# A graph layer on one core: four moves in the written order of its steps

## The chip, the cores and the metric

The kernel runs on one core of one Trainium2 chip. The metric is the device time of one execution in microseconds; the median of three runs of the kernel before is 872.19 us (871.98 to 873.78). Engines are named as in the profile: PE is TensorE, DVE is VectorE, ACT is ScalarE, POOL is GpSimd, SP is SyncE. All times inside the program are microseconds from the start of the profiled span.

## The reference, cut to what matters

There are 3125 nodes with 256 values each and 50000 weighted edges sorted by destination.

```python
xn = layernorm(x)
gnn = xn @ w_self.T + segment_sum(edge_w[:, None] * xn[src], dst) @ w_neigh.T
gnn = gnn / max(norm(gnn), 1e-12)                     # row by row
Q, K, v = elu(xn @ Wq) + 1, elu(xn @ Wk) + 1, (xn @ Wv) / L
msg = (Q @ (K.T @ v)) / (Q . sum(K)) * L              # 8 heads, linear attention
msg = layernorm(msg @ Wm) * g1 + b1
h   = relu(concat(xn, msg) @ W1) @ W2
x   = x + gnn + xn + layernorm(h) * g2 + b2
xn2 = layernorm(x)
gates = top2 of softmax(relu(xn2 @ rw1 + rb1) @ rw2 + rb2), renormalised by a softmax
x   = x + sum over 6 experts of gate * (relu(relu(xn2 @ w1 + b1) @ w2 + b2) @ w3 + b3)
```

## The kernel before, in words

The nodes stand in 25 tiles of 125 rows. For the attention part 5 tiles make a group (5 groups, index g). For the experts the tiles make 7 slabs (4, 4, 4, 4, 3, 3 and 3 tiles, index s). Beside both runs the sum over the edges: 98 "quads" of 512 edges. POOL gathers the rows of a quad from DRAM with four indirect DMAs into a ring of 4 quads (L690), PE sums them with one-hot weights (L880), ACT copies the sums (L1067), PE spreads them over a window of 64 nodes (L769), and DVE adds the window to the accumulator (L1246). POOL may start the gathers of quad q only when PE is done with quad q-4.

All engines follow one list, ORDER, and each takes from it the steps that concern it, in that order. An engine that waits in a step holds back all its later steps. `planned` writes the list; `with_quads` puts the quads (step "G") between its steps by a running clock of estimated costs: a quad is placed where that clock has passed the estimated landing of its gathers (`landed`) by a slack. A "*" in the list is a place where a quad may stand.

The steps that the change and the prediction touch, in one group of the attention part:

- Q0 to Q3: the query product (L813 on PE, two activations L1020 and L1021 on ACT, colB L1329 on DVE). ACT has two buffers, so the third Q of a group waits until DVE has made colB of the first.
- A, T, M: per tile the attention product (L822; DVE L1335 to L1340), its transpose (L829; ACT L1028) and the product with Wm (L838; ACT L1031, DVE L1348).
- S: DVE normalises the five tiles (L1258 to L1352).
- N0 to N4: PE turns each normalised tile (L845), ACT scales it into colD (L1035). H of the group waits for N4.
- c: W1's upper half is split in a high and a low part, once: ACT writes w1x_hi (L1041, 128x1024), DVE w1x_lo (L1306).
- x: the same for the group's own columns, once a group (ACT L1049, DVE L1313).
- H0 to H7: the product with W1 (L760 with xg_hl and w1x, then L863 with colD), 375 columns for H0 to H3 and 250 for H4 to H7.
- P0 to P4: the product with W2, per tile (L870 on PE, rowC L1061 on ACT, L1348 on DVE). R: DVE normalises all five and adds them (L1358, L1364).

And in one slab of the experts:

- J (L897 on PE, L1071 and L1073 on ACT), L0 to L4 (DVE, L1384 to L1404), X (L904), r, l: the edge sum's products, the norms, the turned tiles, and the router.
- s0 to s3 on DVE with e0 and e1 on ACT: the gates (L1423 to L1457). s3 writes gate_pad; g turns it on PE (L925) into gates_col, which only B reads (L953, the experts' last bias).
- E(s, expert, layer, half): an expert's first or second layer, 6 products of 128x500 for each half (L760, ps_big; the high and whole parts on ACT L1098 and L1099; the low part is the step o on DVE, L1463). Y(s, expert, tile): the third layer (L760, ps_row), which DVE adds with its gate (L1471).

SP loads the experts' weights in order (L628). Expert 0's load waits for the last T (L615), expert 2's for the last H (L618). POOL splits each expert's three weights in a high and a low part, two splits behind the gathers of one quad (L705 and L707), from the quad SPLIT_AFTER on, and waits for the load there, in front of its next gathers.

Of the kernel before, what the change touches and what calls it, by code (L numbers as in the profile page):

```python
# [72 lines left out]
def gps_layer_kernel(nc, x, src, dst, edge_w, w_self_t, w_neigh_t, wq, wk, wv, wm, w1, w2, g1c, b1c, g2, b2,  # L73
# [63 lines left out]
    def planned():  # L137
# [3 lines left out]
        for n in range(NT):  # L141
            if n + 2 < NT:
                yield ("D", n + 2)
            yield ("K", n)
            if n >= 2:
                yield ("V", n - 2)
            if n % 2 and 1 <= n // 2 <= NG:
                yield ("z", n // 2 - 1)
            if n % 2 and NG < n // 2 <= 2 * NG:
                yield ("w", n // 2 - 1 - NG)  # L150
            yield ("*",)
# [6 lines left out]
        def of(text, front, back):  # L158
            for token in text.split():
                if token == "*":  # L160
                    yield ("*",)
                elif token[0] == "x":
                    yield ("x", front)
                elif token[0] in "HPR":
                    yield (token[0], back, int(token[1:] or 0))
                elif token[0] in "QATMSN":
                    yield (token[0], front, int(token[1:] or 0))
                else:
                    yield from slab_step(token, 0)

        yield from of("* Q2 Q3 * A0 A1 T0 A2 T1 M0 * A3 T2 M1 A4 T3 M2 * T4 M3 M4 * S", 0, None)
        yield ("c", 0)
        yield ("x", 0)
        yield from of("Q0 * Q1 Q2 * Q3", 1, None)
        yield from of("* N0 N1 N2 N3 N4", 0, None)
        for g in range(NG - 1):
            yield from of("H0 H1 * H2 H3 *" if g == 0 else "H0 Q0 H1 Q1 * Q2 H2 Q3 H3 *", g + 1, g)
            yield from of("A0 A1 T0 H4 A2 T1 M0 * A3 T2 M1 H5 A4 T3 M2 * T4 M3 H6 M4 * S H7 "
                          "P0 * P1 * N0 x P2 N1 P3 * N2 P4 N3 N4 R", g + 1, g)
        yield from of("H0 J0 H1 J1 * H2 J2 H3 J3 L0 H4 H5 L1 * H6 L2 H7 L3 P0 L4 P1 * X0 X1 P2 X2 X3 P3 r P4 R l s0 e0 *",  # L180
                      None, NG - 1)
        extra = {(0, 0): "J0 J1", (0, 1): "J2 J3", (1, 0): "L0", (1, 1): "L1", (2, 0): "L2", (2, 1): "L3",
                 (3, 0): "L4 X0 X1", (3, 1): "X2 X3", (4, 0): "r", (4, 1): "l", (5, 0): "s0 e0 s1", (5, 1): "s2 e1"}
        own = {(0, 0): "s3", (0, 1): "g", (2, 1): "B0 B1", (3, 1): "B2 B3"}
        first = {(0, 0): "s1 s2", (0, 1): "e1 s3 g"}
        for s in range(NS):
            for e in range(NX):
                for m in range(KC):
                    yield ("E", s, e, 0, m)
                if e or s:  # L190
                    s_, e_ = (s, e - 1) if e else (s - 1, NX - 1)
                    for m in range(KC):
                        yield ("o", s_, e_, 1, m)
                    yield from outputs(s_, e_, (s, e))
                else:
                    for m in range(KC):
                        yield ("o", s, e, 0, m)
                for at in range(2):
                    if at:
                        for m in range(KC):  # L200
                            yield ("E", s, e, 1, m)
                    yield ("*",)
                    if s + 1 < NS:
                        for token in extra.get((e, at), "").split():
                            yield from slab_step(token, s + 1)
                    for token in (first if s == 0 and e == 0 else own).get((e, at), "").split():
                        yield from slab_step(token, s)
        for m in range(KC):
            yield ("o", NS - 1, NX - 1, 1, m)
# [19 lines left out]
    def with_quads(split_after):  # L229
# [3 lines left out]
        def landed():  # L233
            done = 0
            for k in range(q):
                done += sum(1 for _ in range(2) if done < 3 * NX and k >= split_after[done // 3])
            return 43.0 + 5.05 * (q + 1) + 4.5 + 2.35 * done

        def due(slack):
            return q < NQ and t >= landed() + slack  # L240
# [1277 lines left out]
```

## Time and profile before

| | us |
|---|---|
| median of 3 runs | 872.19 |
| lowest, highest | 871.98, 873.78 |
| the profiled execution, its own time | 873.8 |
| its span | 872.0 |
| PE busy | 781.5 |
| DVE busy | 541.4 |
| POOL busy | 447.9 |
| ACT busy | 398.7 |

The profiled execution is the slowest of the three; 1.8 us of its time lie outside its span. A row of a timeline gives start, duration, engine, line, operation, what it writes and reads, and in brackets the idle time of the engine before it with what ended it. A row of the chain of work gives start, duration and what ran or was waited for; "issue" there is time in which the profile shows nothing that was waited for.

The program has these stages: the keys of all tiles up to 93 us, group 0 of the attention up to 127 us, then a group each 51.9 us, the last group's end mixed with slab 0 up to 372 us, slab 0 up to about 470 us, and six more slabs.

### The profile page before, as it was taken

To read this page: it belongs to the slowest core of one execution; us is meant where nothing else is said; L and a number is where in the kernel's file an instruction comes from. 1 tells how busy PE (TensorE), PEld (TensorE's weight loads), DVE (VectorE), ACT (ScalarE), POOL (GpSimd) and SP (SyncE) were. 2 spreads that over 40 slices of the span, in tenths; PEclk is the share of its full clock that TensorE was granted. 3 is DMA by queue.
4 is the path that set the end of the run, shared out by engine and by line. 5 is a ranking of instruction groups with operands and counts; after the bars stand their busy time and mean duration, and the time that the engine had idled before them with its cause. 6 is when DMAs were issued, how large, how long until landed. Compare 5 with 4: busy or idle time off the path is not lost.

```text
span 872.0 us, 14592 instructions
## 1 busy us (share of the span) xinstructions
PE 781.5 (90%) x4782; PEld 622.9 (71%) x4782; DVE 541.4 (62%) x1814; ACT 398.7 (46%) x920; POOL 447.9 (51%) x456
## 2 busy tenths in 40 slices
PE   2699879999999999967999989998999999998996
PEld 1487647767676677845777767776778788887886
DVE  6867652665647575784857485758475656557653
ACT  4366452433434343323444535453535556455553
POOL 5477765767777758588756577777710000000000
PEclk9999989999999999988999999999999999999999
DMA  8646532333333323632323333343311000000000
GB/s 217 191 121 228 151 91 63 101 89 105 99 102 105 100 76 109 184 100 79 96 76 99 117 99 96 115 133 101 100 37 35 1 14 30 1 19 1 11 9 18
DMA packets 41102, 76.73 MB, mean 88 GB/s; under 512 B 8307, under 2 KB 26399, under 8 KB 41028
## 3 DMA queue, kind: packets, MB, share of 16 engines
q0 software_dynamic: 18816, 51.41, 20.4%
q1 hardware_dynamic: 21864, 23.78, 9.1%
q8 instruction: 41, 0.67, 0.3%
q10 hardware_dynamic: 348, 0.60, 0.3%
q14 instruction: 33, 0.27, 0.1%
HBM read 66.16 MB, written 9.60 MB: 87 GB/s over the span
## 4 chain that ended last, share of the span: by engine, by line
PE 70%; DVE 17%; issue 5%; ACT 3%; DMA 2%; POOL 2%; DVEq 0%; SPq 0%; ACTq 0%
PE ps_big L760 21%; PE ps_row L760 12%; PE ps_agg L769 6%; PE ps_agg L880 6%; PE ps_big L863 5%; DVE h_hl L1463 4%; PE ps_row L870 3%; PE ps_tr L897 3%; PE ps_att L897 3%; PE ps_row L838 2%; PE ps_big L813 2%; PE ps_agg L760 2%; PE ps_att L822 2%; POOL msg L690 1%; DMA ew_raw<-in_ew 1%
## 5 line engine op out<-in xcount | busy, mean ns | idle before, releaser
L690 POOL DMA_INDIRECT msg<-xn_rows,srcT x392 | 390.8, 997 | 156.3 <-issue 108.9
L760 PE MATMUL ps_row<-ew_hl,h_hl 128*125 128x256 f32 x900 | 123.1, 290 | 17.7 <-DVE h_hl L1463 17.7
L1463 DVE TENSOR_TENSOR h_hl<-h_whole,h_hl 128x500 fp32r<-128x500 f32 (+1 forms) x168 | 100.5, 622 | 60.7 <-ACT h_whole L1099 49.3
L760 PEld LDWEIGHTS ps_row<-ew_hl,h_hl 128*125 128x125 f32 x900 | 113.9, 188 | 29.6 <-issue 26.0
L1098 ACT ACTIVATE h_hl<-ps_big,eb_sb 128x500 fp32r<-128x500 f32 (+1 forms) x146 | 93.8, 642 | 84.4 <-PE ps_big L760 79.2
L760 PE MATMUL ps_big<-h_hl,ew_hl 128*128 128x500 f32 (+1 forms) x504 | 112.5, 372 | 3.4 <-DVE h_hl L1463 3.4
L760 PEld LDWEIGHTS ps_big<-h_hl,ew_hl 128*128 128x128 f32 x504 | 89.5, 188 | 15.4 <-issue 5.5
L1099 ACT ACTIVATE h_whole<-ps_big,eb_sb 128x500 f32<-128x500 f32 (+1 forms) x146 | 92.8, 635 | 0.0
L760 PE MATMUL ps_big<-x_hl,ew_hl 128*128 128x500 f32 (+1 forms) x372 | 90.8, 393 | 0.3
L1471 DVE SCALAR_TENSOR_TENSOR resid<-ps_row,gates_all,resid 125x256 f32<-125x256 f32 x150 | 72.2, 482 | 28.9 <-PE ps_row L760 25.6
L1067 ACT COPY sums<-ps_agg 128x256 f32<-128x256 f32 x98 | 36.5, 373 | 112.5 <-PE ps_agg L769 111.8
L1246 DVE TENSOR_TENSOR accT<-accT,ps_agg 128x128 f32 x98 | 28.0, 286 | 93.0 <-PE ps_agg L769 90.4
L769 PEld LDWEIGHTS ps_agg<-spread_hot,sums 128*128 128x128 f32 x392 | 51.9, 192 | 40.8 <-issue 40.8
L760 PEld LDWEIGHTS ps_big<-x_hl,ew_hl 128*128 128x128 f32 x372 | 68.2, 194 | 13.9 <-ACT h_whole L1099 2.7
L880 PE MATMUL ps_agg<-msg,onehot 128*32 128x256 f32 x784 | 63.0, 393 | 9.0 <-DMA msg<-xn_rows,srcT 9.0
L769 PE MATMUL ps_agg<-spread_hot,sums 128*128 128x64 f32 x392 | 65.3, 290 | 0.4 <-DVE accT L1246 0.4
L863 PE MATMUL ps_big<-colD,w_sb 128*128 128x375 f32 (+1 forms) x160 | 49.9, 434 | 0.0
L760 PE MATMUL ps_big<-xg_hl,w1x_hi 128*128 128x376 f32 (+1 forms) x160 | 42.6, 354 | 7.4 <-issue 7.4
L870 PE MATMUL ps_row<-w_sb,hid 128*125 128x256 f32 x200 | 47.4, 380 | 0.0
L1055 ACT ACTIVATE hid<-ps_big 128x375 f32<-128x375 f32 (+1 forms) x40 | 17.2, 431 | 64.4 <-PE ps_big L863 64.4
L760 PE MATMUL ps_big<-wkv_hi,xk_hl 128*125 128x512 f32 x100 | 40.2, 444 | 5.0 <-DVE xk_hl L1133 5.0
L880 PEld LDWEIGHTS ps_agg<-msg,onehot 128*32 128x32 f32 x784 | 15.5, 108 | 37.0 <-issue 29.9
(250 smaller groups left out, 1238.6 us busy)
## 6 DMA issues: line engine op xcount, KB each, us to landing
msg<-xn_rows,srcT POOLq DMA_INDIRECT x392
ew_raw<-in_ew SPq DMA_DIRECT2D x18, 256.0 KB, 4.4
xn_columns<-xnT SPq DMA_DIRECT2D x5, 625.0 KB, 6.6
resid<-in_x SPq DMA_DIRECT2D x5, 560.0 KB
out_rows<-resid SPq DMA_DIRECT2D x4, 500.0 KB
xn_rows<-xn_rows SPq DMA_DIRECT2D x3, 560.0 KB
xn_slab<-xn_columns SPq DMA_DIRECT2D x3, 500.0 KB, 4.2
xn_slab<-xn_columns SPq DMA_DIRECT2D x3, 375.0 KB, 3.6
```

Of the source, the lines that this page charges most:

```text
L690: nc.gpsimd.indirect_dma_start(out=msg[:, place, :], out_offset=None, in_=xn_dram[:, :], in_offset=bass.IndirectOffsetOnAxis(ap=srcT[:, q ...
L760: last = nc.tensor.matmul(out, w, x, start=(k == 0), stop=(k == len(steps) - 1 and not more))
L769: last = nc.tensor.matmul(ps_agg[:, 1, k * WIN:(k + 1) * WIN], sums[:, k * 128:(k + 1) * 128], spread_hot[:, q % RQ, :], start=True, stop= ...
L863: last = nc.tensor.matmul(bank[:, 0:n * TR], w1_sb[:, KC + c, mine], colD[:, c, t0 * TR:(t0 + n) * TR], start=False, stop=(c == KC - 1))
L870: last = nc.tensor.matmul(bank[0:TR, 0:D], hid[:, c, k * TR:(k + 1) * TR], w2_sb[:, c, :], start=(c == 0), stop=(c == H1 - 1))
L880: last = nc.tensor.matmul(ps_agg[HOT * c:HOT * (c + 1), 0, 0:D], onehot[:, q % RQ, c, :], msg[:, (q % RQ) * QC + c, :], start=True, stop=True)
L897: last = nc.tensor.matmul(bank[0:TR, 0:D], col[:, c, :], w[:, c, :], start=(k == 0 and c == 0), stop=(k == 1 and c == KC - 1))
L1067: nc.scalar.copy(sums[:, :], ps_agg[:, 0, 0:D]).then_inc(s_part, 1)
L1098: nc.scalar.activation(hi[:, 0, m, 0:w], bank[:, 0:w], ACT.Relu, bias=bias)
L1099: nc.scalar.activation(whole[:, 1, m, 0:w], bank[:, 0:w], ACT.Relu, bias=bias).then_inc(s_ev["E"], 1)
L1463: nc.vector.tensor_tensor(out=hl[:, 1, m, 0:w], in0=whole[:, 1, m, 0:w], in1=hl[:, 0, m, 0:w].bitcast(F32), op=ALU.subtract).then_inc(lo, 1)
L1471: nc.vector.scalar_tensor_tensor(out=resid[:, n, :], in0=bank[0:TR, 0:D], scalar=gates_all[:, n, e:e + 1], in1=resid[:, n, :], op0=ALU.mul ...
```

## The change

Four edits, all of them of the order. First, in group 0, x stands behind K20 in the key stage and c between A4 and T3; both stood behind S. Second, in groups 1 to 4 the turned tiles N2 and N4 move one product forward, so that P4 stands behind N4. Third, the first slab's g stands one expert later. Fourth, `landed` adds 4 us to the estimate of a quad's landing once a weight split has been done, so that `with_quads` places the quads from there on later. SPLIT_AFTER changes with it from 46, 49, 52, 52, 52, 54 to 46, 48, 52, 52, 52, 53, which puts the two first splits of expert 1 behind quad 48 and not 49.

```diff
@@ planned
             if n >= 2:
                 yield ("V", n - 2)
+            if n == 20:
+                yield ("x", 0)
...
+                elif token == "c":
+                    yield ("c", 0)
...
-        yield from of("* Q2 Q3 * A0 A1 T0 A2 T1 M0 * A3 T2 M1 A4 T3 M2 * T4 M3 M4 * S", 0, None)
-        yield ("c", 0)
-        yield ("x", 0)
+        yield from of("* Q2 Q3 * A0 A1 T0 A2 T1 M0 * A3 T2 M1 A4 c T3 M2 * T4 M3 M4 * S", 0, None)
...
-                          "P0 * P1 * N0 x P2 N1 P3 * N2 P4 N3 N4 R", g + 1, g)
+                          "P0 * P1 * N0 x P2 N1 N2 P3 * N3 N4 P4 R", g + 1, g)
...
-        first = {(0, 0): "s1 s2", (0, 1): "e1 s3 g"}
+        first = {(0, 0): "s1 s2", (0, 1): "e1 s3", (1, 1): "g"}
...
-                    for token in (first if s == 0 and e == 0 else own).get((e, at), "").split():
+                    for token in (first if s == 0 and e < 2 else own).get((e, at), "").split():
@@ with_quads, landed
-            return 43.0 + 5.05 * (q + 1) + 4.5 + 2.35 * done
+            return 43.0 + 5.05 * (q + 1) + 4.5 + 2.35 * done + (4.0 if done else 0.0)
```

The changed file is two lines longer from here on: its L762 is L760 before, L847 is L845, and so on.

PE at the end of the first of the four groups, before: P3 (four products), a quad (L880, L769), N2, P4, N3, N4, and H0 of the next stretch (L760).

```order
L870 MATMUL ps_row<-w_sb,hid 125x256 x4
L880 MATMUL ps_agg<-msg,onehot 32x256 x4
L769 MATMUL ps_agg<-spread_hot,sums 128x64 x2
L845 MATMUL ps_tr<-ident,rowA 128x125 x2
L870 MATMUL ps_row<-w_sb,hid 125x256 x4
L845 MATMUL ps_att<-ident,rowA 128x125 x2
L845 MATMUL ps_tr<-ident,rowA 128x125 x2
L760 MATMUL ps_big<-xg_hl,w1x_hi 128x376 x2
```

And after, from N1 on:

```order
L847 MATMUL ps_att<-ident,rowA 128x125 x2
L847 MATMUL ps_tr<-ident,rowA 128x125 x2
L872 MATMUL ps_row<-w_sb,hid 125x256 x4
L882 MATMUL ps_agg<-msg,onehot 32x256 x4
L771 MATMUL ps_agg<-spread_hot,sums 128x64 x2
L847 MATMUL ps_att<-ident,rowA 128x125 x2
L847 MATMUL ps_tr<-ident,rowA 128x125 x2
L872 MATMUL ps_row<-w_sb,hid 125x256 x4
L762 MATMUL ps_big<-xg_hl,w1x_hi 128x376 x2
```

N2 now stands ahead of P3, and P4 between N4 and H0.

DVE at S of group 0, before: the tail of S (L70, L1352), c (L1306), x (L1313), and colB of the next group (L1329).

```order
L70 SCALAR_TENSOR_TENSOR rs_g<-rt_g,rs_g 125x5
L1352 TENSOR_SCALAR rowA<-rowA,mv_g,rs_g 125x256 x5
L1306 TENSOR_TENSOR w1x_lo<-w1x_raw,w1x_hi 128x1024
L1313 TENSOR_TENSOR xg_hl<-xnT,xg_hl 128x2x376
L1313 TENSOR_TENSOR xg_hl<-xnT,xg_hl 128x2x250
L1329 SCALAR_TENSOR_TENSOR colB<-el_e,el_r 128x375 x2
```

And after:

```order
L70 SCALAR_TENSOR_TENSOR rs_g<-rt_g,rs_g 125x5
L1354 TENSOR_SCALAR rowA<-rowA,mv_g,rs_g 125x256 x5
L1331 SCALAR_TENSOR_TENSOR colB<-el_e,el_r 128x375 x2
L1331 SCALAR_TENSOR_TENSOR colB<-el_e,el_r 128x250
```

The three operations between S and colB are gone from here.

PE in slab 0, before, from the last J of slab 1 on: J3 (L897), g (L925), E of expert 1 (ps_big), and Y of expert 0 (ps_row), with two quads in and behind it.

```order
L897 MATMUL ps_tr<-wn_sb,accT 125x256 x2
L925 MATMUL ps_att<-ident,gate_pad 18x125 x4
L760 MATMUL ps_big<-x_hl,ew_hl 128x500 x12
L760 MATMUL ps_row<-ew_hl,h_hl 125x256 x12
L880 MATMUL ps_agg<-msg,onehot 32x256 x4
L769 MATMUL ps_agg<-spread_hot,sums 128x64 x2
L760 MATMUL ps_row<-ew_hl,h_hl 125x256 x12
L880 MATMUL ps_agg<-msg,onehot 32x256 x4
L769 MATMUL ps_agg<-spread_hot,sums 128x64 x2
L760 MATMUL ps_big<-h_hl,ew_hl 128x500 x12
```

And after:

```order
L899 MATMUL ps_tr<-wn_sb,accT 125x256 x2
L882 MATMUL ps_agg<-msg,onehot 32x256 x4
L771 MATMUL ps_agg<-spread_hot,sums 128x64 x2
L762 MATMUL ps_big<-x_hl,ew_hl 128x500 x12
L762 MATMUL ps_row<-ew_hl,h_hl 125x256 x24
L882 MATMUL ps_agg<-msg,onehot 32x256 x4
L771 MATMUL ps_agg<-spread_hot,sums 128x64 x2
L762 MATMUL ps_big<-h_hl,ew_hl 128x500 x12
L927 MATMUL ps_att<-ident,gate_pad 18x125 x4
```

g has moved behind the second layer of expert 1. Up to Y of expert 0 both orders hold the quads up to 55; quads 56 and 57, then 58, stand one place later. In slabs 1 and 2 the quads stand at the same places with a number lower by one, and slab 3 holds three quads in place of two.

## Rows read from the trace of the kernel before

**Rows 1.** The page: busy time by engine, and PE's granted clock in 40 slices.

```profile
PE 781.5 (90%) x4782; PEld 622.9 (71%) x4782; DVE 541.4 (62%) x1814; ACT 398.7 (46%) x920; POOL 447.9 (51%) x456
...
PEclk9999989999999999988999999999999999999999
```

**Rows 2.** The page: the chain that ended last, share of the span by engine.

```profile
PE 70%; DVE 17%; issue 5%; ACT 3%; DMA 2%; POOL 2%; DVEq 0%; SPq 0%; ACTq 0%
```

**Rows 3.** Busy time in stretches: bounds, length, busy by engine, PE's clock, DMA.

```profile
370.00:430.00 60.00, 44.89 (x243) 34.59 (x242) 42.16 (x127) 20.77 (x45) 50.50 (x52) 0.89 0.31 90
```

**Rows 4.** Timeline of DVE, the end of S in group 0.

```profile
118.66 1.21 DVE L1306 TENSOR_TENSOR w1x_lo<-w1x_raw,w1x_hi 128x1024 fp32r<-128x1024 f32 x1
119.80 1.52 DVE L1313 TENSOR_TENSOR xg_hl<-xnT,xg_hl 128x752 fp32r<-128x752 f32 x2
121.24 0.99 DVE L1329 SCALAR_TENSOR_TENSOR colB<-el_e,el_r 128x375 f32<-128x375 f32 x2
```

**Rows 5.** Timeline of ACT behind it.

```profile
121.87 0.38 ACT L1020 ACTIVATE el_e<-ps_big 128x250 f32<-128x250 f32 x1 [4.39 <-DVE colB L1329]
```

**Rows 6.** Timeline of PE: the last key product, then H0 of group 0.

```profile
90.49 0.47 PE L760 MATMUL ps_big<-wkv_hi,xk_hl 128*125 128x512 f32 x1
...
127.37 0.97 PE L760 MATMUL ps_big<-xg_hl,w1x_hi 128*128 128x376 f32 x2 [1.05 <-issue]
```

**Rows 7.** Timeline of DVE: the last columns that the keys need.

```profile
89.94 0.40 DVE L1133 TENSOR_TENSOR xk_hl<-xnT,xk_hl 128x250 fp32r<-128x250 f32 x1
```

**Rows 8.** The chain of work, end of group 0.

```profile
173.85 1.58 issue
...
184.56 0.59 PE ps_agg L769 x4
```

**Rows 9.** Timeline of ACT: the copies of N3 and N4.

```profile
173.73 0.81 ACT L1035 ACTIVATE colD<-ps_att,b_sb,g_sb 128x125 f32<-128x125 f32 x2
174.42 0.81 ACT L1035 ACTIVATE colD<-ps_tr,b_sb,g_sb 128x125 f32<-128x125 f32 x2
```

**Rows 10.** Timeline of DVE behind R of group 0.

```profile
181.52 0.54 DVE L1329 SCALAR_TENSOR_TENSOR colB<-el_e,el_r 128x375 f32<-128x375 f32 x1
...
182.81 0.29 DVE L1246 TENSOR_TENSOR accT<-accT,ps_agg 128x128 f32 x1 [0.18 <-PE ps_agg L769]
```

**Rows 11.** The chain of work: gathers' landings and expert 2's load.

```profile
323.04 2.99 DMA msg<-xn_rows,srcT
...
357.46 0.59 SPq L603
...
359.26 5.37 DMA ew_raw<-in_ew
...
381.30 3.76 DMA msg<-xn_rows,srcT
```

**Rows 12.** Timeline of POOL: the wait for expert 2, quad 58's last gather.

```profile
364.68 0.61 POOL L705 CAST ew_hl<-ew_raw 128x512 fp32r<-128x512 f32 x1 [6.63 <-DMA ew_raw<-in_ew]
...
417.67 0.94 POOL L690 DMA_INDIRECT msg<-xn_rows,srcT  x1 [0.30 <-issue]
```

**Rows 13.** Timeline of PE, the waits from group 4's end through slab 0.

```profile
326.17 0.64 PE L880 MATMUL ps_agg<-msg,onehot 128*32 128x256 f32 x8 [0.76 <-DMA msg<-xn_rows,srcT]
...
375.41 1.03 PE L880 MATMUL ps_agg<-msg,onehot 128*32 128x256 f32 x8 [3.97 <-DMA msg<-xn_rows,srcT]
...
385.19 0.64 PE L880 MATMUL ps_agg<-msg,onehot 128*32 128x256 f32 x8 [4.22 <-DMA msg<-xn_rows,srcT]
...
404.96 0.99 PE L925 MATMUL ps_att<-ident,gate_pad 125*18 125x125 f32 x4 [6.00 <-DVEq L1457]
405.61 4.81 PE L760 MATMUL ps_big<-x_hl,ew_hl 128*128 128x500 f32 x12
...
422.29 3.19 PE L760 MATMUL ps_row<-ew_hl,h_hl 128*125 128x256 f32 x24 [0.92 <-DVE h_hl L1463]
...
429.78 2.98 PE L760 MATMUL ps_big<-x_hl,ew_hl 128*128 128x500 f32 x12
```

## The prediction

> **What bounds the kernel now.** I read the page's busy times first: PE is busy for 781.5 us of a span of 872.0 [rows 1], and the chain that ended last runs on PE for 70% and on DVE for 17% [rows 2]. So PE's own list sets the time, and a change of order can pay only where PE stands. PE's clock row has three low places, slices 6, 18 and 19 [rows 1], which is 109 to 131 us and 371 to 414 us. The next view is the table by stretches: from 370 to 430 us PE is busy for 44.9 of 60 us at a mean clock of 0.89, while POOL is busy for 50.5 [rows 3]. That is slab 0, the one place where PE loses much. Then I read the timelines around every wait of PE over 0.3 us. They show three kinds: the start of the first H of group 0 [rows 4 to 6], one wait of 1.58 us at the end of each of the first four groups [rows 8], and three waits of 3.97, 4.22 and 6.00 us in slab 0 [rows 13].
>
> **Group 0: c and x leave DVE's tail.** Behind S, DVE does c from 118.66 and x from 119.80, and comes to colB only at 121.24: 2.58 us [rows 4]. ACT has waited 4.39 us for that colB when it starts the third query tile at 121.87 [rows 5]; behind it on ACT stand the copies of N0 to N4, and behind those H0 on PE at 127.37 [rows 6]. With c and x gone colB starts at 118.66, the third query tile at 119.3, and H0 2.58 us earlier. What it costs elsewhere: c now stands on DVE between A4 and the statistics of M2, where DVE has idle time of 0.5 to 1.0 us between its operations, and its 1.21 us reach just to the next statistics; on ACT it delays T3's copy by half a microsecond, of which PE sees perhaps 0.2. x's 1.52 us on DVE fall into the key stage, where DVE has the last tile's low columns ready at 90.27 or so [rows 7] and PE takes them at 90.49 [rows 6]: slack 0.2 against a delay of some 0.7, so 0.5. Net 2.58 - 0.2 - 0.5 = 1.9. Bounds: 0 (both costs three times as large) and 2.6, with up to 2.7 more if the low clock in slice 6 goes too, which I don't count, since PE still stands for some 4 us there.
>
> **The W2 product behind the turned tiles.** Before, PE ends N4 at 173.85 and stands for 1.58 us [rows 8] until ACT has copied N3 and N4, two times about 0.7 us from 173.73 [rows 9]. After, N3 and N4 are turned 1.73 us earlier, ACT copies them from about 172.0 to 173.5 while PE is in P4, and H0 starts when PE is free, at 173.85, since the same instructions lie in front of it. That gains the 1.58, with 0.2 of room. What is late next is DVE: P4's statistics come 0.43 later, so R ends 0.43 later. Before, colB comes at 181.52 and the window of the quad there at 182.81 [rows 10]; after, colB comes at 181.95, the builds at 182.4 and the window's addition is done at about 183.3, while PE, 1.58 us early, wants to spread the next quad's sums at 184.56 - 1.58 = 182.98 [rows 8] and must have that window added. Stall 0.45. Net 1.13 for each of three groups, 3.4. The fourth end of a group has other work behind it (J in place of Q), so R hides there. But there two quads stand side by side in the new order, and the second waits for ACT's copy of the first: again 0.45. There too the 0.76 us that PE waits for quad 47 at 326.17 [rows 13] goes, as that quad now stands 13 us of PE's work later. Net 1.58 + 0.76 - 0.45 = 1.9. Bounds of all four: 0.5 each (2.0) and 7.1.
>
> Sum up to the last H: 1.9 + 3.4 + 1.9 = 7.2 us. POOL can follow: after 175 us it has waited for PE for about 5 us above its own pace, and it is a ring of quads ahead, 9 to 16 us from the end of a gather to PE's use of it.
>
> **Slab 0.** Here POOL is the clock. SP issues expert 2's load when the last H is done, at 357.46, the last part lands 5.37 us after 359.26 [rows 11], and POOL, which has waited 6.63 us for it [rows 12], then alternates gathers and splits until quad 58, whose last gather starts at 417.67 [rows 12]. None of this is touched but its start. So it comes 7.2 us earlier: 410.5. From the start of a quad's last gather to its landing it is 2.99 or 3.76 us [rows 11], say 3.3, so quad 58 can be used at 413.8. In the new order PE uses it right ahead of B0, B1 and the first E of expert 3: 413.8, plus 1.2 for the quad (0.59 for its second half [rows 8]) and 0.4 for the two B, makes 415.4. Before, that E starts at 429.78 [rows 13]. It is 14.4 us earlier, 7.2 more than at the last H.
>
> Is PE there in time? The three waits total 14.19 us [rows 13], and what stands in their place must be less by 7.2. Quad 53 lands (by 375.41 - 7.2) at 368.2, and now E of expert 0 stands ahead of it; quad 55 lands at about 387.0 and ends at 388.2, behind all four J. From there e0, s3 and two low parts on DVE take 4.3 to 6.8 us (the upper end is what s3 with e1 took before, up to 404.96), and the 2.9 us of E of expert 1 lie beside them, not behind. Y of expert 0 so starts at 392.5 to 395.0; then Y 3.2, quad 56 1.2, E 2.9, g 0.8, E 2.9, a wait for DVE of 0.9, Y 3.2, quad 57 1.2 and E 2.9 make 19.2 (E, Y and the wait from [rows 13]): PE is at quad 58 at 411.7 to 414.2, against a landing at 413.8. Both paths end together, so I take POOL's. Behind it DVE's L3 (2.5 us) waits for quad 58's window and delays the next low parts: 0.6 back.
>
> g's own move costs nothing: its 0.8 us stand on PE either way, and B, which alone needs it, comes an expert later. The late quads are not lost: slabs 1 and 2 hold as many at the same places, and the one left over (1.2 us) stands in slab 3, as it stood in slab 0 before. SPLIT_AFTER's first change needs expert 1's load one quad earlier: it is issued after N4, which is 1.7 us earlier than before against P4, so it lands as the splits are due; 0 to 0.5, taken at 0. Once the ring is full again (before, POOL waits for PE again from quad 64 on) POOL has room to follow.
>
> **The sum.** 7.2 + 7.2 - 0.6 = 13.8 us. Against the profiled execution's 873.8 that is 860.0; that execution stood 1.6 above the median, so 858.4 for the median of 872.19. For slab 0's term the ends are 0 (all three waits come back in other places) and 11; with the other bounds the gain runs from 4 to 20.
>
> **The rivals.**
> - The waits of slab 0 only change their place. For it: DVE is busy for 42.2 of the 60 us there [rows 3], and R of the last group, s0 and both chains of gates stand in one row on it, with POOL's splits beside them. Against it: before, PE had nothing in front of s3 to do, and now it has E. The gain is then the 7.2 up to the last H less 0.6: 865.6.
> - More than I forecast: the waits end on PE's path, the clock no longer falls (4.81 us for twelve products at 405.61 against 2.98 at 429.78 [rows 13]; 1.8 there, and up to 2.7 in group 0), and quad 58 lands in 3.0: gain near 18, so 854.
> - Slower: the clock. The row at 405.61 shows it: after 6.00 us without a product PE runs at the lower level, 1.2 GHz, and E takes 1.83 us longer [rows 13]. After the change PE has in slab 0 not three long waits but five or six (quad 53, the first low parts, quad 55, Y of expert 0, quad 58), each short of work behind it. If every group of products between 361 and 415 us ran at that level, eleven groups of twelve would cost 11 x 1.83 = 20 us and the four J some 5, which is 11 more than the gain: 883. It decides against the change from eight slow groups on. Against it: two of eleven such groups were slow before, and the waits now are shorter than 6.00.
> - It does not do what it says: the later quads block POOL's ring, its splits come later by what I gain, and E waits for them. Quad 51's gathers need quad 47 done, which PE now does at about 331 while POOL comes to them at about 343: 12 us of room. Time 872.
>
> The Trainium skill speaks against this change in "TensorE: Matmul & The Clock Gate", section "HAM oscillation — how this bites in real kernels": waits for data between short stretches of products drop the clock anew each time, so that every stretch starts at the lower level. By that rule the slower rival is the case. The trace agrees after the 6.00 us wait only; the E behind it is slow, and by 422 us PE is at its full clock.
>
> **How the numbers follow.** A difference under 0.2%, 1.7 us, can't be told from none. Forecast 0.56, with a range of its own of 855 to 862; waits moved 0.20; more 0.14; no change 0.05; slower 0.05. So faster is 0.90, same 0.05, slower 0.05. The range of 853.5 to 866 holds the forecast, the first rival and most of the second, and leaves out 0.2.
>
> **What would show it.** The first H0 about 1.9 us earlier, at 125.5; no "issue" of 1.58 us ahead of the four later ones, and a short wait for DVE's window in the second quad behind; ends of groups that are 1.1 us closer together. SP's load of expert 2 at 350.3. In slab 0 no wait at g, one of some 4 us ahead of Y of expert 0, and a wait for quad 58's gathers; the first E of expert 3 at 415.4. From there to the end the same distance as before, 444 us. The forecast is wrong if that E comes after 420 us, if PE waits at s3 as long as before, or if the distance to the end grows by more than 2 us.

## The result, and the profile after

The changed kernel took 860.35 us in the median of its first four runs (858.8 to 861.86), against 872.27 for the kernel before (four runs, 871.98 to 873.78): a ratio of 0.986, with a 95% interval of 0.984 to 0.988. Five further runs beside the variants below gave a median of 858.56 us and a ratio of 0.984 (0.982 to 0.987); the median of all nine is 858.8. The forecast was 858.4 in a range of 853.5 to 866. So the time was right. What follows also shows that two terms behind it were wrong and partly made each other good.

The page of the changed kernel, its rows that answer to [rows 1, 2]:

```profile
span 857.0 us, 14592 instructions
...
PE 778.6 (91%) x4782; PEld 621.4 (73%) x4782; DVE 541.5 (63%) x1814; ACT 398.2 (46%) x920; POOL 453.2 (53%) x456
...
PEclk9999989999999999979999999999999999999998
...
PE 64%; DVE 19%; POOL 6%; issue 5%; ACT 3%; DMA 2%; DVEq 0%; SPq 0%; ACTq 0%
```

The same instructions run, and PE is busy for nearly as long. POOL is busy 5.3 us longer, though it has the same work. The chain went from PE (70 to 64%) to DVE and POOL (2 to 6%): slab 0's limit is now in plain sight. Of the clock's two low places in slab 0 that of slice 19 is gone; slice 18 (364 to 386 us) stands at 0.7 where it stood at 0.8, and the last slice is new at 0.8.

**The start of group 0 and the ends of the groups.** PE's timeline, answering to [rows 6, 8] (columns: start, duration, engine, line, output and inputs, and in brackets the idle time ahead and what ended it):

```profile
123.45 0.96 PE L762 MATMUL ps_big<-xg_hl,w1x_hi 128*128 128x376 f32 x2 [1.05 <-issue]
...
179.21 0.63 PE L771 MATMUL ps_agg<-spread_hot,sums 128*128 128x64 f32 x4 [0.46 <-DVE accT L1248]
...
343.65 0.64 PE L882 MATMUL ps_agg<-msg,onehot 128*32 128x256 f32 x8 [0.56 <-issue]
```

H0 of group 0 starts at 123.45 in place of 127.37. The 1.58 us ahead of each later H0 are gone, and in the second quad behind stands the short wait that was forecast: 0.46 here, then 0.85 and 0.39 at the next two ends, and 0.56 at the two adjacent quads of the last one. The forecast was 0.45 for each.

**Slab 0.** PE's timeline, answering to [rows 13]:

```profile
361.77 2.96 PE L762 MATMUL ps_big<-x_hl,ew_hl 128*128 128x500 f32 x12
372.38 1.08 PE L882 MATMUL ps_agg<-msg,onehot 128*32 128x256 f32 x8 [7.64 <-DVE onehot L1233]
...
388.11 2.98 PE L762 MATMUL ps_big<-x_hl,ew_hl 128*128 128x500 f32 x12
...
392.10 3.40 PE L762 MATMUL ps_row<-ew_hl,h_hl 128*125 128x256 f32 x24 [1.00 <-DVE h_hl L1465]
...
404.84 4.59 PE L762 MATMUL ps_row<-ew_hl,h_hl 128*125 128x256 f32 x24 [2.26 <-DVE h_hl L1465]
...
413.77 0.64 PE L882 MATMUL ps_agg<-msg,onehot 128*32 128x256 f32 x8 [0.43 <-DMA msg<-xn_rows,srcT]
...
415.35 3.01 PE L762 MATMUL ps_big<-x_hl,ew_hl 128*128 128x500 f32 x12
```

The waits of 3.97, 4.22 and 6.00 are gone, 14.19 us. In their place stand 7.64, 1.00 and 2.26 us, and quad 58 waits 0.43 for its gathers. The 7.64 us, at quad 53, were not forecast. What DVE and ACT did in them:

```profile
364.07 5.04 DVE L1360 SCALAR_TENSOR_TENSOR rowC<-rowC,mv_g,g_bc 125x256 f32<-125x256 f32 x5
369.14 2.07 DVE L1366 SCALAR_TENSOR_TENSOR resid<-rowC,rs_g,resid 125x256 f32<-125x256 f32 x5
...
371.55 0.21 DVE L1430 TENSOR_TENSOR sm<-sm,sv 125x24 f32<-125x24 f32 x1
...
372.25 0.28 DVE L1248 TENSOR_TENSOR accT<-accT,ps_agg 128x128 f32 x1
...
371.80 0.22 ACT L1089 ACTIVATE sm<-sm 125x24 f32<-125x24 f32 x1 [11.35 <-DVE sm L1430]
371.92 0.35 ACT L1069 COPY sums<-ps_agg 128x256 f32<-128x256 f32 x1
```

The profile names DVE's onehot for the 7.64 us. By the kernel's code that build is for quad 54; what quad 53 still needs then is ACT's copy, which ends at 372.27. DVE is in R of the last group until 371.1, then does s0. ACT has e0 (L1089) ahead of its copy of quad 52's sums (L1069), so PE may not write the sums of quad 53 before 372.3. Before the change quad 52 stood ahead of P4, R, l0, s0 and e0 in every list; its copy and its window were done before R began.

The chain of waits of the same stretch begins with expert 2's load and ends with quad 58:

```profile
349.84 5.87 DMA ew_raw<-in_ew
...
410.90 2.74 DMA msg<-xn_rows,srcT
413.77 0.64 PE ps_agg L882 x8
```

All that lies between is POOL's gathers and splits. That much of "here POOL is the clock" holds.

**The start-up must be taken off first.** The two executions differ in the key stage, by how long PE waits at about 41 us, with nothing of the change ahead of it. Before and after:

```profile
41.27 0.79 PE L760 MATMUL ps_big<-wkv_hi,xk_hl 128*125 128x512 f32 x1 [2.46 <-DVE xk_hl L1133]
```

```profile
40.95 0.50 PE L762 MATMUL ps_big<-wkv_hi,xk_hl 128*125 128x512 f32 x1 [0.79 <-DVE xk_hl L1135]
```

So the tables below count from quad 5's first product on PE, the last quad that x does not delay (87.56 us before, 85.80 after). 1.76 us of the 15.0 between the two spans are this offset. It is not the change's: of the thirteen traces of this case six have quad 5 at 85.5 to 85.9 us and seven at 87.1 to 87.6, and the variants of the changed kernel, with the same steps up to there, stand in both groups. Whether it comes by chance or goes with the program is open; the one kernel traced twice had 85.80 and 85.94. In us from quad 5:

| kernel | first H0 | last H | first E, slab 0 | first E of expert 3 | first E, slab 1 | end of span |
|---|---|---|---|---|---|---|
| before | 39.81 | 268.52 | 289.68 | 342.22 | 380.21 | 784.44 |
| changed | 37.65 | 260.86 | 275.97 | 329.55 | 366.39 | 771.20 |
| gain | 2.16 | 7.66 | 13.71 | 12.67 | 13.82 | 13.24 |

### The profile page after: what moved, and what is told of

Its sections match the earlier page's. It is cut to its first block, busy times and chain, and to the rows that moved or that the text cites. A ratio compares the mean times of both kernels' runs of the same rounds, so it can differ in the third digit from the quotient of the medians.

```text
span 857.0 us, 14592 instructions
## 1 busy us (share of the span) xinstructions
PE 778.6 (91%) x4782; PEld 621.4 (73%) x4782; DVE 541.5 (63%) x1814; ACT 398.2 (46%) x920; POOL 453.2 (53%) x456
## 4 chain that ended last, share of the span: by engine, by line
PE 64%; DVE 19%; POOL 6%; issue 5%; ACT 3%; DMA 2%; DVEq 0%; SPq 0%; ACTq 0%
PE ps_big L762 19%; PE ps_row L762 12%; PE ps_agg L771 5%; PE ps_agg L882 5%; PE ps_big L865 4%; DVE h_hl L1465 4%; PE ps_row L872 4%; POOL msg L692 3%; PE ps_row L840 3%; PE ps_tr L899 2%; PE ps_att L899 2%; POOL ew_hl L709 2%; PE ps_agg L762 2%; PE ps_att L824 2%; POOL ew_hl L707 1%
## 5 line engine op out<-in xcount | busy, mean ns | idle before, releaser
L762 PE MATMUL ps_row<-ew_hl,h_hl 128*125 128x256 f32 x900 | 124.3, 292 | 20.2 <-DVE h_hl L1465 20.1
L1465 DVE TENSOR_TENSOR h_hl<-h_whole,h_hl 128x500 fp32r<-128x500 f32 (+1 forms) x168 | 102.9, 637 | 57.5 <-ACT h_whole L1101 41.9
L762 PEld LDWEIGHTS ps_row<-ew_hl,h_hl 128*125 128x125 f32 x900 | 115.2, 190 | 32.3 <-issue 28.4
L762 PE MATMUL ps_big<-h_hl,ew_hl 128*128 128x500 f32 (+1 forms) x504 | 112.4, 372 | 3.5 <-DVE h_hl L1465 3.5
L762 PEld LDWEIGHTS ps_big<-h_hl,ew_hl 128*128 128x128 f32 x504 | 89.5, 188 | 15.3 <-issue 5.6
L762 PE MATMUL ps_big<-x_hl,ew_hl 128*128 128x500 f32 (+1 forms) x372 | 88.2, 385 | 0.3
L1069 ACT COPY sums<-ps_agg 128x256 f32<-128x256 f32 x98 | 36.6, 373 | 108.7 <-PE ps_agg L771 108.3
L762 PEld LDWEIGHTS ps_big<-x_hl,ew_hl 128*128 128x128 f32 x372 | 66.1, 188 | 12.9 <-ACT h_whole L1101 2.2
L762 PE MATMUL ps_big<-wkv_hi,xk_hl 128*125 128x512 f32 x100 | 39.8, 439 | 4.1 <-DVE xk_hl L1135 2.7
L762 PE MATMUL ps_big<-xg_hl,w1x_hi 128*128 128x376 f32 (+1 forms) x160 | 42.4, 353 | 1.0 <-issue 1.0
```

The source lines that it names most:

```text
L762: last = nc.tensor.matmul(out, w, x, start=(k == 0), stop=(k == len(steps) - 1 and not more))
L1069: nc.scalar.copy(sums[:, :], ps_agg[:, 0, 0:D]).then_inc(s_part, 1)
L1465: nc.vector.tensor_tensor(out=hl[:, 1, m, 0:w], in0=whole[:, 1, m, 0:w], in1=hl[:, 0, m, 0:w].bitcast(F32), op=ALU.subtract).then_inc(lo, 1)
```

## The experiments

Ten variants and the changed kernel once more ran, each beside runs of the kernel before (their medians: 871.89 for e1 to e4, 872.08 for e5 to e10, 872.67 for e11). Four undo one part each of the change. Six others look for what bounds slab 0. Their milestones stand in one table at the end of this section.

**e1_cx_back: c and x of group 0 back behind S.**

```
-            if n == 20:
-                yield ("x", 0)
...
-... A4 c T3 M2 * T4 M3 M4 * S"
+... A4 T3 M2 * T4 M3 M4 * S"  then  ("c", 0), ("x", 0)
```

> The changed kernel with one part undone: c and x of group 0 stand on DVE behind S again. Theory A (the gains along PE's list add up, since POOL starts its splits when PE's last H is done): H0 of group 0 comes 1.9 (forecast) to 2.85 us later (what the two traces show beyond the offset of the key stage), and the end with it: 860.35 + 1.9 to 2.9 = 862.3 to 863.2. Rival B (from expert 2's load on POOL's own chain is the clock, and it would have been there anyway): the first E of expert 3 stays at 415.4 and the time at 860.4.

Measured: 861.97 us (ratio 0.988, 0.985 to 0.991). H0 is back at 39.82 from quad 5, 2.17 later:

```profile
126.92 0.97 PE L760 MATMUL ps_big<-xg_hl,w1x_hi 128*128 128x376 f32 x2 [1.05 <-issue]
```

The first E of expert 3 comes 2.44 later and the end 2.30; the time is just under the 862.3 expected. Theory A holds and B, that POOL's own chain would swallow it, falls: POOL's chain starts from PE's last H.

**e2_w2_back: the ends of the groups in the old order.**

```
-"P0 * P1 * N0 x P2 N1 N2 P3 * N3 N4 P4 R"
+"P0 * P1 * N0 x P2 N1 P3 * N2 P4 N3 N4 R"
```

> The changed kernel with one part undone: the last turned tiles N2 to N4 and the products P3, P4 stand in the old order at the ends of the four groups. Theory A: the wait of 1.58 us ahead of each H0 comes back, 4 x 1.58 = 6.3, and the short waits in the second quad behind go (0.46, 0.85, 0.39 and 0.56 = 2.3): last H 4.1 us later, time 860.35 + 4.1 = 864.4 (the forecast counted 1.13 for each, 4.5, so 864.9). Rival B (POOL's chain is the clock and swallows it): 860.4 to 861.5.

Measured: 864.45 us (0.991, 0.988 to 0.994). The wait of 1.58 is back at all four places, the short ones behind are gone but for the 0.56:

```profile
171.28 0.58 PE L762 MATMUL ps_big<-xg_hl,w1x_hi 128*128 128x376 f32 x2 [1.58 <-issue]
```

The last H is 5.02 later, the first E of expert 3 4.60, the end 4.65. A holds.

**e3_quads_back: the quads at their old places.**

```
-            return 43.0 + 5.05 * (q + 1) + 4.5 + 2.35 * done + (4.0 if done else 0.0)
+            return 43.0 + 5.05 * (q + 1) + 4.5 + 2.35 * done
```

> The changed kernel without the 4.0 in the planner's due time: quads 47 to 59 stand at their old, earlier places, g stays an expert later. Theory A (the later quads carry slab 0's term, as E of expert 0 now fills the wait for quad 53's gathers): the three waits for gathers and for s3 come back, slab 0's 7.2 us go and with them 0.2 at quad 47: 867.5. Rival B (slab 0's term comes from g's move, or from the shorter e0-to-Y chain that any order gives): 861 to 863.

Measured: 864.26 us (0.991, 0.988 to 0.994), between the two. PE's waits in slab 0 are nearly those of before, but the third is 4.07 in place of 6.00:

```profile
367.74 1.08 PE L882 MATMUL ps_agg<-msg,onehot 128*32 128x256 f32 x8 [4.44 <-DMA msg<-xn_rows,srcT]
...
377.68 1.08 PE L882 MATMUL ps_agg<-msg,onehot 128*32 128x256 f32 x8 [3.86 <-DMA msg<-xn_rows,srcT]
```

The first E of expert 3 is 3.75 later and the last H at the same place. So the quads' delay is worth some 3.8 us, half of what the forecast gave it.

**e5_g_back: g back behind s3, quads late.**

```
-first = {(0, 0): "s1 s2", (0, 1): "e1 s3", (1, 1): "g"}
+first = {(0, 0): "s1 s2", (0, 1): "e1 s3 g"}
```

> The changed kernel with one part undone: g of slab 0 stands again right behind s3, ahead of E of expert 1; the quads stay late. Forecast's view (g costs its 0.8 us wherever it stands): 860.4. Rival (g is the place where PE stands for s3, so with it ahead of E of expert 1 nothing fills that wait; with the quads in their old places the move was worth some 3 us, worked out from the traces of e3_quads_back and of the kernel before): 861.5 to 863.5, with a wait of 1.5 to 3 us at g, until about 390.5.

Measured: 863.3 us (0.990, 0.987 to 0.992). PE waits for s3 at g, and then again at Y of expert 1:

```profile
392.47 0.59 PE L927 MATMUL ps_att<-ident,gate_pad 125*18 125x125 f32 x4 [2.42 <-DVEq L1459]
...
411.62 3.21 PE L762 MATMUL ps_row<-ew_hl,h_hl 128*125 128x256 f32 x24 [3.00 <-DVE h_hl L1465]
```

Behind the wait at g the E of expert 1 takes 4.53 us in place of 2.98, at the lower clock level; the slow Y of the changed kernel (4.59) is fast here (3.21), so the clock's part about cancels. The first E of expert 3 is 2.13 later, the end 3.12. The rival holds: g's move is a part that pays, not one that costs nothing.

The four parts undone give 2.44 + 4.60 + 3.75 + 2.13 = 12.9 us at expert 3's E, against 12.67 for the whole change. They add up.

**e6_after_again: the changed kernel once more.**

> The changed kernel itself once more, for a firmer median beside its variants: 860.4, between 858.8 and 862. Theory of the scatter (PE's waits at about 32 to 41 us, the low clock after a wait near 618 us, 1.4 us, and the low clock in the last Y, 1.4 us, each come or don't come in one execution): the profile differs from the first one of this kernel only in those three places.

Measured: 858.56 us (858.46 to 860.7), a little under the range expected. The theory of the scatter misses one place: in this execution the clock fell early in group 0's attention (1.24 us for four products that take 0.72 in the first profile), and H0 came 2.80 us later from quad 5. The other places are where PE starts slow behind a wait of 1.75 us near 618 us, and the last Y (3.16 us here, 3.89 in the first profile, 2.49 in the kernel before). This kernel's second profile, its first one, and the kernel before:

```profile
102.80 1.24 PE L824 MATMUL ps_att<-kv_bd,colB 128*125 128x132 f32 x4 [0.74 <-DVE rowB L1342]
...
619.84 4.55 PE L762 MATMUL ps_row<-ew_hl,h_hl 128*125 128x256 f32 x24 [1.75 <-DVE h_hl L1465]
```

```profile
618.07 3.21 PE L762 MATMUL ps_row<-ew_hl,h_hl 128*125 128x256 f32 x24 [1.75 <-DVE h_hl L1465]
...
848.63 3.89 PE L762 MATMUL ps_row<-ew_hl,h_hl 128*125 128x256 f32 x18 [1.81 <-DVE h_hl L1465]
```

```profile
634.05 4.59 PE L760 MATMUL ps_row<-ew_hl,h_hl 128*125 128x256 f32 x24 [1.75 <-DVE h_hl L1463]
```

The same wait, 1.75 us, is followed by slow products in two of the three and not in the third. That place is worth 1.4 us. The changed kernel's nine times lie within 3.4 us; those of the kernel before lie within 5.9 (868.88 to 874.82), and no second trace shows why. Counted from the last H, the E of expert 3 comes 68.7 and 68.5 us later in the two traces of the changed kernel, so slab 0 repeats to 0.2 us. No other trace has group 0's fall.

**e4_q52_ahead: quad 52 ahead of s0 and e0 in every list.**

```
+    ORDER.remove(("G", 52))
+    ORDER.insert(ORDER.index(("s", 0, 0)), ("G", 52))
```

> The changed kernel with quad 52's step one place earlier in every engine's list: ahead of s0 and e0 of slab 0 in place of behind them (PE's own order is unchanged; on ACT the copy of its sums stands ahead of e0's Exp, on DVE its window's addition ahead of s0). Theory C (the wait of 7.64 us at quad 53 is ACT's copy behind the Exp, which waits for DVE's s0 behind R): the wait falls to what quad 53's gathers need, 2 to 4.5 us, so J of slab 1 starts 3 to 5 us earlier. Then under A' (POOL's chain up to quad 58 sets the first E of expert 3) that E stays at about 415 and a longer wait of 3 to 5 us stands ahead of quad 58: time 859.5 to 860.5. Under B' (PE's and DVE's path over Y of expert 0 sets it) the E comes 3 us earlier: 857.

Measured: 859.57 us (0.986, 0.983 to 0.990).

```profile
366.14 0.64 PE L886 MATMUL ps_agg<-msg,onehot 128*32 128x256 f32 x8 [1.59 <-DMA msg<-xn_rows,srcT]
371.77 1.09 PE L775 MATMUL ps_agg<-spread_hot,sums 128*128 128x64 f32 x4 [4.99 <-DVE accT L1252]
```

Theory C was half right. The copy on ACT is out of the way and quad 53 starts when its gathers land, but its spread then waits 4.99 us for the window's addition in quad 52's step on DVE, which stands behind R all the same. J of slab 1 starts 1.4 us earlier from quad 5, not 3 to 5. The first E of expert 3 stays (330.09 against 329.55), as A' says.

**e7_R_behind: R of the last group behind s2.**

```
-... P3 r P4 R l s0 e0 *"
+... P3 r P4 l s0 e0 *"
...
+                    if (s, e, at) == (0, 0, 0):
+                        yield ("R", NG - 1, 0)
```

> The changed kernel with R of the last group (its two passes over five tiles on DVE, 10.2 us in the trace, from 360.9 to 371.1) moved from ahead of l0, s0 and e0 to behind s2 of slab 0. Theory C2 (the 7.64 us at quad 53 and, with quad 52 ahead, the 4.99 us at its spread are both DVE's list behind R): quad 53 starts at its landing, 366.1, its spread has no wait, and J of slab 1 starts at 367.8 in place of 374.3. Then A' (the quads' gathers on POOL set the first E of expert 3 through quad 58, landing at 413.8): it stays at 415, waits of 2 to 5 us stand at quads 54, 55 and 58, time 860 (859.5 to 861). B' (PE's and DVE's path sets it): 854 to 856.

Measured: 859.8 us (0.985, 0.983 to 0.987).

```profile
368.57 0.64 PE L884 MATMUL ps_agg<-msg,onehot 128*32 128x256 f32 x8 [1.75 <-DMA msg<-xn_rows,srcT]
...
386.86 1.03 PE L884 MATMUL ps_agg<-msg,onehot 128*32 128x256 f32 x8 [4.06 <-DMA msg<-xn_rows,srcT]
...
414.88 0.64 PE L884 MATMUL ps_agg<-msg,onehot 128*32 128x256 f32 x8 [0.28 <-DMA msg<-xn_rows,srcT]
```

C2 holds: no wait at the spread, and J of slab 1 starts 6.5 us earlier from quad 5 than in the changed kernel (369.63 - 87.61 against 374.30 - 85.80). And A' holds: the time comes back at quads 55 and 58, whose gathers land within 0.7 us of where they landed (quad 58's last gather at 324.38 from quad 5, against 325.10). The first E of expert 3 is 0.7 earlier, the time unchanged.

**e8_R_and_quads: and PE takes quads 53 to 58 later.**

```
+            if done and q >= 53:
+                return 346.0 + 9.55 * min(q - 53, 5) + 5.05 * max(q - 58, 0)
```

> As e7_R_behind, and from quad 53 on the planner's landing times are those of the trace (9.55 us from quad to quad while POOL splits weights between them, 5.05 after), so PE takes quads 53 to 58 some 5 us after they land: quad 56 stands ahead of the first E of expert 3, quads 57 and 58 behind it. Under A' (what is left of slab 0's waits is the wait for gathers in front of a list that didn't need them yet) the waits for gathers go, the first E of expert 3 comes at 400 to 404 in place of 415.35, and the time is 849 to 853 if POOL has room to follow, 855 if the ring of quads gives part of it back in slab 1. Rival D (DVE beside POOL's splits is the bound in slab 0, whatever the order): the waits turn to DVE's low parts, E of expert 3 at 410 to 413, time 856 to 858.

Measured: 859.72 us (0.985, 0.982 to 0.988). The six times lie in two groups, 856.55 to 857.19 and 862.26 to 862.67, and the traced one is 862.26, so neither the median nor the end says much; the rows of slab 0 do. No wait for gathers is left there, and the first E of expert 3 comes only 1.6 us earlier. PE's row, then a table by stretch (bounds, length, busy by engine with instructions, PE's clock, DMA share, GB/s):

```profile
389.98 5.45 PE L766 MATMUL ps_row<-ew_hl,h_hl 128*125 128x256 f32 x24 [10.42 <-DVE h_hl L1469]
```

```profile
380.00:390.00 10.00, 0.02 (x1) 0.05 (x1) 9.41 (x24) 0.85 (x2) 8.46 (x10) 0.61 0.57 183
```

PE does nothing for ten microseconds while DVE is busy for 9.41 of 10. A' (that E at 400 to 404) falls here and rival D holds in its mechanism: once PE doesn't wait for gathers, it waits for DVE. Its numbers were somewhat too good: in the changed kernel's times the E comes at 413.8 (328.00 + 85.80) and not at 410 to 413.

**e9_R_late_quads: R further back, behind L2 of slab 1.** The edit is `(s, e, at) == (0, 2, 0)` in e8's, and POOL's splits of expert 5 from quad 59 on.

> As e8_R_and_quads, but R of the last group stands behind L2 of slab 1, ahead of the second layer of expert 2, in place of behind s2; POOL takes expert 5's splits from quad 59 on, as the load of that expert waits for R. Theory D (DVE's list beside POOL's splits is the bound of slab 0, not POOL's gathers): s3 starts about 378 in place of 383.7, Y of expert 0 at 382 to 384 in place of 389.98 with a wait of 3 us in place of 10.42, the first E of expert 3 at 408 to 410, and the 10 us of R give back some 3 us at Y of expert 2; time 854 to 856. Rival E (DVE's sum is the bound, not the order: 10 us of R anywhere before 420 cost the same): E of expert 4 comes as in e8, time 859 to 860.

Measured: 858.37 us (0.984, 0.982 to 0.986).

```profile
380.49 4.59 PE L766 MATMUL ps_row<-ew_hl,h_hl 128*125 128x256 f32 x24 [2.37 <-DVE h_hl L1469]
...
395.93 3.21 PE L766 MATMUL ps_row<-ew_hl,h_hl 128*125 128x256 f32 x24 [2.61 <-DVE h_hl L1469]
...
403.38 3.01 PE L766 MATMUL ps_big<-x_hl,ew_hl 128*128 128x500 f32 x12
413.99 5.30 PE L766 MATMUL ps_row<-ew_hl,h_hl 128*125 128x256 f32 x24 [7.60 <-DVE h_hl L1469]
```

The first half went further than theory D said: Y of expert 0 at 380.49, and the first E of expert 3 at 403.38, 11.7 us earlier than in the changed kernel, counted from quad 5. The second half went to rival E: 7.60 us, not 3, come back at Y of expert 2 behind the moved R, and at slab 1 only 2.3 of the 11.7 are left. The time lies between the two theories (854 to 856 and 859 to 860). Both R and expert 5's splits moved against e8, and no run parts them.

**e10_R_late: the same, quads as in the changed kernel.**

> As e9_R_late_quads but with the quads where the changed kernel has them, so that quad 58 stands ahead of the first E of expert 3. Theory A' (with these places POOL's gathers set that E through quad 58, whatever DVE does): waits of 1.7 at quad 53, 4 at quad 55 and some 5 at quad 58, E of expert 3 at 415 to 416, time 859 to 861. Under theory D alone it would be as e9, 854 to 856.

Measured: 862.05 us (0.988, 0.986 to 0.990), over all that was expected. This run did not tell its theories apart as meant: with expert 5's splits moved, POOL's chain to quad 58 was shorter too. POOL's last gather of quad 58, and PE:

```profile
404.58 0.95 POOL L694 DMA_INDIRECT msg<-xn_rows,srcT  x1 [0.30 <-issue]
```

```profile
411.41 2.98 PE L764 MATMUL ps_big<-x_hl,ew_hl 128*128 128x500 f32 x12
421.88 3.53 PE L764 MATMUL ps_row<-ew_hl,h_hl 128*125 128x256 f32 x15 [7.49 <-DVE h_hl L1467]
```

The row of Y is cut where the view ends, at 425 us; the whole Y takes 5.12. The gather is 7.8 us earlier than in the changed kernel (from quad 5), the E of expert 3 5.4, and the quad had no wait: it did not set that E here. So the number expected, 415 to 416, was missed because a second thing was changed, and the run neither shows nor refutes A'. Then 7.49 us come back behind R, as in e9.

**e11_R_in_three: R in three steps.** One step for its statistics behind L2, one for its first pass behind B1, one for its second behind X1 of slab 1; expert 5's splits from quad 60 on.

```
+                    for part, place in enumerate(((0, 2, 0), (0, 2, 1), (0, 3, 0))):
+                        if (s, e, at) == place:
+                            yield ("R", NG - 1, part)
```

> As e9_R_late_quads, with R of the last group cut in three steps: its statistics (3.1 us on DVE) behind L2 of slab 1, its first pass over five tiles (2.1 us) behind B1, its second (2.1 us) behind X1 of slab 1; POOL takes expert 5's splits from quad 60 on. Theory D (the order on DVE is the bound): the wait of 7.60 us ahead of Y of expert 2 falls to 3 to 5 us, as only 5 of R's 7.2 us still stand ahead of it, and expert 3 and 4 come 2.5 to 4 us earlier; time 1.5 to 3.5 us under e9's, 855 to 857. Rival E (DVE's sum is the bound): what leaves the wait ahead of Y of expert 2 comes back ahead of Y of expert 3; time as e9, 858.

Measured: 856.6 us (854.08 to 860.19; 0.982, 0.980 to 0.985), the best of all.

```profile
411.31 4.65 PE L767 MATMUL ps_row<-ew_hl,h_hl 128*125 128x256 f32 x24 [5.47 <-DVE h_hl L1472]
```

The wait falls to 5.47, not quite to the 3 to 5 expected, and slab 1 starts 3.5 us earlier than in e9 and 5.9 earlier than in the changed kernel: D, the order on DVE, holds against E. Only 0.8 of the 3.5 us are there at the E of expert 3. By the medians it is 2.2 us under the changed kernel's nine runs; the two intervals overlap, so the gain rests on the trace, which is that of the shortest of the five (854.08).

The milestones, in us from quad 5:

| kernel | last H | first E, slab 0 | E of expert 3 | first E, slab 1 | end |
|---|---|---|---|---|---|
| e1 | 263.26 | 278.37 | 331.99 | 368.89 | 773.50 |
| e2 | 265.88 | 280.99 | 334.15 | 371.06 | 775.85 |
| e3 | 260.66 | 282.49 | 333.30 | 371.05 | 775.16 |
| e4 | 260.94 | 276.05 | 330.09 | 366.94 | 772.17 |
| e5 | 260.83 | 275.95 | 331.68 | 368.41 | 774.32 |
| e6 | 262.76 | 277.88 | 331.24 | 368.13 | 772.96 |
| e7 | 261.13 | 276.25 | 328.85 | 365.73 | 771.69 |
| e8 | 260.84 | 275.95 | 328.00 | 366.03 | 773.41 |
| e9 | 260.92 | 276.03 | 317.82 | 364.06 | 769.44 |
| e10 | 260.59 | 275.70 | 324.17 | 370.08 | 773.66 |
| e11 | 260.53 | 275.64 | 317.07 | 360.53 | 766.54 |

## Why the prediction was right, and where not

The sum was 1.9 + 5.3 + 7.2 - 0.6 = 13.8 us. Counted from quad 5 the traces give 2.16 + 5.50 + 5.01 + 0.57 = 13.24. Up to the last H the mechanism was right. Behind it a term too large by 2.2 and one too small by 1.2 partly made each other good, which was luck.

- **c and x.** Forecast 1.9, measured 2.16 (2.17 in e1). The costs were 0.51 us between quads 5 and 6 (x, with a wait of 0.33 at the last key product) and 0.18 at the first attention product; 0.5 and 0.2 had been taken. That H0 came at 123.45 and not at 125.5 is the start-up's 1.76. Right.
- **The ends of the groups.** Forecast 5.3 with quad 47's 0.76; the last H gains 7.66 in all, so 5.5, and e2 alone gives 5.0. Right; the four stalls came where forecast, 2.26 us in all against 1.8. SP's load of expert 2 was issued at 348.68 against 350.3 forecast, again the offset.
- **Slab 0, its size.** Forecast 7.2 beyond the last H. The E of expert 3 stood at 415.35, on the forecast's 415.4, but only with the start-up's 1.76 in it. From quad 5 the gain is 12.67 and not 14.4, so slab 0's own term is 5.0. The step that failed is "none of this is touched but its start": POOL ends its wait for expert 2 7.16 us earlier (277.12 to 269.96 from quad 5), but starts quad 58's last gather only 5.01 us earlier (330.11 to 325.10). POOL's 24 split operations between took 25.93 us in place of 23.88, with the same work. In e3 and e5 they took 24.09 and 24.08, and that gather stands at 323.29 and 323.13. Its casts, before and after (the three numbers are least, median and most, in ns):

```profile
L705 POOL CAST ew_hl<-ew_raw x12: 602/617/1060, 364.7 to 411.8; 128x512 fp32r<-128x512 f32 x12
```

```profile
L707 POOL CAST ew_hl<-ew_raw x12: 602/706/1057, 355.8 to 404.1; 128x512 fp32r<-128x512 f32 x12
```

Four of the 24 lie beside R's first pass, and these are only some 0.4 us longer together. The long ones are those beside DVE's low parts: casts of 1.01 to 1.06 us and subtractions of 1.58 to 1.61 where most others take 0.6 and 1.3. Before there were three of them, in the changed kernel seven. So by the traces it is mostly the new place of the low parts against the splits that cost the time; no run isolates it. Three rows of the changed kernel:

```profile
366.63 0.80 POOL L707 CAST ew_hl<-ew_raw 128x512 fp32r<-128x512 f32 x1
...
402.07 3.63 DVE L1465 TENSOR_TENSOR h_hl<-h_whole,h_hl 128x500 fp32r<-128x500 f32 x3
...
404.11 1.06 POOL L707 CAST ew_hl<-ew_raw 128x512 fp32r<-128x512 f32 x1
```

- **Slab 0, its parts.** The forecast gave all of it to the quads' delay and nothing to g. e3 gives the quads 3.75, e5 gives g 2.13. The error was to see g as work of 0.8 us; it was the point where PE stood for s3, and now E of expert 1 fills most of that time.
- **The waits in slab 0.** Forecast some 4 us at Y of expert 0; measured 1.00 there. Forecast no wait at quad 53 but for its landing; measured 7.64. The first missed that s3 would take 1.6 us (from 388.91) where before it took 4.8 (from 400.01), as it no longer ran beside POOL's splits. The second missed that moving quad 52 behind R, s0 and e0 moves that step's copy and window addition too, on ACT and DVE. Every instruction of a moved step counts, and the forecast did not count those of quad 52 itself. It cost nothing, since quad 58's landing decided (e4, e7).
- **What comes behind.** The distance from the E of expert 3 to the end is 441.65, before 442.22. Forecast 0.6 more, measured 0.6 less; the Y at 634.05 was slow before and its like at 618.07 was not, the last Y was slow after (3.89 us), each worth 1.4, so chance is larger here than either.
- **The rivals.** That the waits only move: half true, since 7.64, 1.00, 2.26 and 0.43, 11.3 us, stand where 14.19 stood. The slower one, by the clock: in slab 0 the slow groups of products are those behind 7.64 (2.02 and 1.91 us for J products that take 1.08 and 1.03 later) and behind 2.26 (4.59 for 3.20); the rest ran at the higher level. It needed eight slow groups, and the changed kernel had no more than three. The argument for it was the Trainium skill's rule that waits for data between short stretches of products drop the clock anew each time ("TensorE: Matmul & The Clock Gate", section "HAM oscillation — how this bites in real kernels"). The traces bear it out in kind, in e8 too, where 5.45 us for 3.20 follow the wait of 10.42. The forecast read the kernel before wrongly here: it found the lower level behind the 6.00 us only, but quad 53's first products behind 3.97 took 1.03 us where 0.64 is usual, and the first J behind 4.22 took 2.02 for 1.08. So all three old waits had slow products behind them. By the rows, an estimate, the lower level lengthened PE's products in slab 0 by some 5.5 us before and 4.3 after.

**What bounds slab 0** is then not POOL alone. With the quads where they are it is POOL's chain to quad 58 (e7), but PE comes to that quad only 0.3 to 0.4 us before its gathers land, so the two paths end almost together, as the forecast had them. With the quads later it is DVE's list, busy over nine tenths of the stretch of the wait (e8), and R's 7 to 10 us on it come back wherever they stand ahead of expert 3 (e9, e10). Cut up, they come back less (e11). What was not tried is taking work off DVE in slab 0; how low it can go stays open.

## What to carry over

Count what a moved step issues on every engine, the moved step's own copies and additions included, and ask in which list they now stand behind a long one. A small instruction can be where an engine waits: its worth is the wait that other work can fill, not its duration. And take a milestone from the profile that lies ahead of the change as zero: here the start-up's 1.76 us made a term of 5.0 look like 6.8, close to the 7.2 that were forecast.

## What the runs showed of the hardware

DVE and POOL slowed each other, by more than I had counted with. R's first pass over five tiles (two inputs in SBUF) took 2.07 us in the kernel before, where POOL was at gathers, and 5.04 in the changed one, where POOL was at its casts and subtractions:

```profile
377.58 2.07 DVE L1358 SCALAR_TENSOR_TENSOR rowC<-rowC,mv_g,g_bc 125x256 f32<-125x256 f32 x5
```

It was 4.4 to 5.3 us in each of the six other runs with it beside splits (e1, e2, e4, e5, e6, e8) and 2.06 to 2.13 in the five where POOL was at gathers (e3, e7, e9, e11) or idle (e10). Twenty-four split operations of POOL, from its wait for expert 2 on, took 23.7 to 25.9 us over the runs, a single cast among them 0.60 to 1.12; the long ones stand beside DVE's low parts, which read two inputs in SBUF too. The Trainium skill says it ("SBUF — State Buffer", section "SBUF: two separate sides"): DVE and GpSimd share one pair of ports as an exclusive lock, which an operation on DVE with two inputs in SBUF takes against a GpSimd operation that reads SBUF. The trace agrees, with 2.07 against 5.04; and the gathers' instructions did not slow this pass, which took 2.06 to 2.13 us beside them and 2.07 with POOL idle.

The clock stood at its lower level, 1.2 GHz, behind waits of 10.42, 7.64, 6.00, 3.97 and 2.26 us, and at 2.4 GHz behind one of 2.61 (e9: the Y behind it took 3.21 us). Behind 4.22 us quad 54's first products were still fast (0.64) and the next ones slow (1.12 for 0.66). Behind a wait of 1.75 it was low in one execution of the changed kernel and not in another. The length of the wait alone does not tell it.
